# Two transformer layers on eight cores: normalising the first token tiles one by one, earlier requests for the first weights, and zeros on TensorE at the start

## What was changed

`normalise(n)` follows `moments(n)` directly for the tiles 0 to 3, in VectorE's queue, and ScalarE's `turned(n)` is put ahead of `deviation(n + 1)` for the same tiles. The second, third and fourth quarter of Wv are requested after 1, 3 and 4 normalised tiles instead of 3, 4 and 5. GpSimd sets a tile of zeros, and TensorE multiplies it 14 times (128 by 128, by 512 columns) into a PSUM bank before it waits for the first token tile.

```diff
+    ZERO = ar.place("ZERO", [128, 512], BF16, 137 * KB)
...
+    EARLY = 4
...
+        e.memset(ZERO[:, :], 0.0).then_inc(zero, 1)
         for q in range(4):
             if q:
-                e.wait_ge(nrm0, q + 2)
+                e.wait_ge(nrm0, (1, 3, 4)[q - 1])
             e.dma_start(out=WV0[:, q, :, :], in_=Wv0_d[q]).then_inc(d_wv0[q], 16)
...
+        t.wait_ge(zero, 1)
+        for _ in range(14):
+            t.matmul(BK(7), ZERO[:, 0:128], ZERO[:, :], start=True, stop=True)
         t.wait_ge(d_first, 32)
         turn(0)
...
-        moments(0)
-        for n in range(TTILES):
+        for n in range(EARLY):
+            moments(n)
+            normalise(n)
+        moments(EARLY)
+        for n in range(EARLY, TTILES):
             if n + 1 < TTILES:
                 moments(n + 1)
             normalise(n)
...
         deviation(0)
+        turned(0)
         deviation(1)
-        turned(0)
         for u in range(NV):
             if u in TURN_AT:
-                if TURN_AT[u] + 1 < TTILES:
-                    deviation(TURN_AT[u] + 1)
-                turned(TURN_AT[u])
+                n = TURN_AT[u]
+                if n < EARLY:
+                    turned(n)
+                if n + 1 < TTILES:
+                    deviation(n + 1)
+                if n >= EARLY:
+                    turned(n)
             if u:
                 values(u - 1)
```

More of the change, by code:

```diff
@@ L341, in build @@
     d_out = [sem("d_out0"), sem("d_out1")]
+    zero = sem("zero")
     vones, bvb_cp = sem("vones"), sem("bvb_cp")
```

## What the kernel has to compute

```python
x = L0_attn_x                        # (8, 2048, 1024), float32
xn = _layernorm(x)                   # layer 0
s = causal_attention_16_heads(xn, Wq, Wk, Wv, Wo)   # q and k are turned by position (rope)
g = silu(_L0_ffn_ref(xn, w_gate, w_up, w_down))     # hidden size 3072
x = x + s * g
xn = _layernorm(x)                   # layer 1
s = _L1_attn_ref(xn, ...)            # softmax over exp(-squared distance)
g = silu(_L1_ffn_ref(xn, W[ids], b[ids], weights))  # eight adapters, mixed
return x + s * g
```

## Where the time went without the edit

| | |
|---|---|
| median of 3 runs | 1515.74 us (1514.11 to 1516.68) |
| profiled execution | 1514.7 us, span of the slowest core (core 0) 1512.7 us |
| spans of the eight cores | 1512.7, 1504.1, 1511.6, 1501.3, 1501.3, 1508.4, 1498.1, 1511.8 us |
| granted clock of core 0, mean | 0.993 |
| busy on core 0 | TensorE 97%, VectorE 46%, ScalarE 43%, GpSimd 14% |
| chain that ended last | TensorE 91%, DMA 4%, VectorE 2% |

### Its profile

One profiled execution on the slowest core, in us unless ns is written; L12 is line 12 of the kernel. 1 busy time (PEld: TensorE's weight loads), 2 busy tenths in 40 slices (PEclk: granted clock), 3 DMA queues, 4 the chain that ended last, 5 costly groups with the idle time before them and its releaser, 6 DMA issues.

```text
span 1512.7 us, 22789 instructions; the slowest of 8 cores (1498.1 to 1512.7 us)
## 1 busy us (share of the span) xinstructions
PE 1462.5 (97%) x7416; PEld 652.6 (43%) x7416; DVE 698.9 (46%) x1226; ACT 647.7 (43%) x913; POOL 218.5 (14%) x303
## 2 busy tenths in 40 slices
PE   4999999999999999999999998989999999999998
PEld 3643444444444444444444443434444444444443
DVE  4534545555435356465552222456610422455555
ACT  2523454555454544545555443455433023533330
POOL 0101010010011100110101110024300000432230
PEclk9999999999999999999999999999999999999999
DMA  7544555465465655555555596483302101022222
GB/s 181 140 98 78 105 121 119 104 124 112 105 155 119 140 115 116 121 116 106 120 105 92 102 179 142 133 262 118 142 27 33 24 0 56 1 77 80 68 80 87
DMA packets 87552, 158.92 MB, mean 105 GB/s; under 512 B 19528, under 2 KB 27976, under 8 KB 86032
## 3 DMA queue, kind: packets, MB, share of 16 engines
q0 software_dynamic: 28016, 54.54, 23.0%
q1 hardware_dynamic: 58416, 99.76, 21.3%
q10 hardware_dynamic: 1008, 3.18, 0.8%
HBM read 186.53 MB, written 25.43 MB: 140 GB/s over the span
## 4 chain that ended last, share of the span: by engine, by line
PE 91%; DMA 4%; DVE 2%; issue 1%; ACT 1%; POOL 1%; SPq 0%; DVEq 0%; ACTq 0%; POOLq 0%
PE PS L777 22%; PE PS L787 9%; PE PS L711 7%; PE PS L837 7%; PE PS L996 7%; PE PS L966 7%; PE PS L820 5%; PE PS L906 4%; PE PS L939 4%; PE PS L976 4%; PE PS L949 4%; PE PS L690 4%; PE PS L895 3%; PE PS L757 1%; DMA recs<-rc 1%
## 5 line engine op out<-in xcount | busy, mean ns | idle before, releaser
L1362 ACT ACTIVATE ET<-PS,negB 128x1024 bf16<-128x1024 f32 (+1 forms) x320 | 311.8, 1025 | 269.0 <-PE PS L820 268.8
L777 PE MATMUL PS<-XN,WR 128*128 128x512 bf16 x1536 | 358.3, 379 | 2.4 <-DVE mx L1068 1.4
L777 PEld LDWEIGHTS PS<-XN,WR 128*128 128x128 bf16 x1536 | 143.2, 98 | 185.7 <-issue 29.5
L787 PE MATMUL PS<-H,WR 128*128 128x512 bf16 x768 | 181.2, 382 | 6.8 <-DVE WVS L1118 6.1
L1351 ACT ACTIVATE TH<-PS 128x512 f32<-128x512 f32 x128 | 76.3, 597 | 173.3 <-PE PS L777 109.9
L837 PE MATMUL PS<-ET,VX 128*65 128x512 bf16 (+3 forms) x640 | 144.2, 348 | 0.0
L1083 DVE SCALAR_TENSOR_TENSOR PB<-TH,PS 128x512 bf16<-128x512 f32 x96 | 66.0, 688 | 125.7 <-ACT TH L1351 125.5
L711 PE MATMUL PS<-XN,WR 128*128 128x512 bf16 x512 | 119.2, 379 | 1.0 <-ACT VX L1327 0.8
L996 PE MATMUL PS<-ET,VO 128*128 128x512 bf16 x512 | 114.7, 379 | 1.0 <-DVE FT L1274 1.0
L787 PEld LDWEIGHTS PS<-H,WR 128*128 128x128 bf16 x768 | 71.5, 98 | 101.6 <-issue 25.3
L1087 DVE SCALAR_TENSOR_TENSOR H<-PS,PB 128x512 bf16<-128x512 f32 x96 | 66.2, 690 | 69.1 <-PE PS L777 69.1
(11 more groups left out here) (127 smaller groups left out, 1566.2 us busy)
## 6 DMA issues: line engine op xcount, KB each, us to landing
WLAND<-WselT SPq DMA_DIRECT2D x128, 256.0 KB, 3.6
WR<-wgb POOLq DMA_DIRECT2D x48, 256.0 KB, 4.1
WR<-wub POOLq DMA_DIRECT2D x48, 256.0 KB, 4.2
WR<-wdb POOLq DMA_DIRECT2D x48, 256.0 KB, 4.8
XL<-x SPq DMA_DIRECT2D x16, 512.0 KB, 6.6
RB<-recs SPq DMA_DIRECT2D x64, 128.0 KB, 3.7
X<-x1park SPq DMA_DIRECT2D x32, 256.0 KB, 3.8
outT<-X SPq DMA_DIRECT2D x32, 256.0 KB, 2.5
```

Of the source, the lines that this page charges most:

```text
L777: mm = t.matmul(FB(n), W[:, k, :], XN[:, k, ds(hf * 1024 + b * 512, 512)], start=(k == 0), stop=(k == EC - 1))
L787: mm = t.matmul(FB(n), W[:, k, :], H[:, hc, ts(b, 512)], start=(hc == 0), stop=(hc == HCH - 1))
L1362: s.activation(ET[:, g % 2, a, :, c0:512], PS3[:, 2 * a:2 * a + 2, c0:512], AF.Exp, bias=negB[:, 2 * hp + a:2 * hp + a + 1], scale=0.125). ...
```

## Forecast, written ahead of the run

TensorE was taken as the limit over the whole span (97% busy). The terms 4.28 + 1.49 + 2 - 1 = 6.8 us came off 1515.7 us, giving 1509 us, between 1502 and 1514.

## Timing with the edit

New time over old: 0.9986, so close to no change.

The changed kernel takes 1514.05 us in the median, the kernel before 1515.73 us beside it; the ratio is 0.9986, with a 95% interval of 0.9980 to 0.9993. The medians are over all executions, the ratio is over those in which no die ran at a lower clock, so the two differ a little. By the ratio it is 0.14% (2.1 us) faster: less than a third of the 6.8 us forecast. The time is just outside the range, and the change is within the 0.2% that had 0.13 of the chances. The profiled execution has a span of 1512.2 us on its slowest core, which is now core 5 (1499.9 to 1512.2 us over the cores).

A forecast was written before the change was run, and what follows sets the result against it.

The forecast's parts named there:

- The pause for the second quarter of Wv and the products at half clock behind it go: Before and just after 29.96 us on the profiled core: 4.28 us of TensorE idle and 1.49 us of slowed products saved.
- Two microseconds are gained at the first two tiles, one is lost to the slower round: First token tiles: 2 us gained at the first two, 1 us lost as normalising and copying no longer overlap statistics; an estimate.
- the two terms for the pause: Start, at the second quarter of Wv: 4.28 us TensorE idle, and 1.49 us extra in the 16 products that follow.
- TensorE's work after that only moves forward: Everything after the start: with TensorE 97% busy, time lost before its first unbroken stretch reaches the end almost whole; 6.8 us.
- The slowest core should gain what the profile shows: Whole kernel: the slowest cores are those with the Wv pause, so the slowest gains 6.8 us, from 1515.7 to 1509 us.
- The zeros count for nothing: Start, before the first tokens: the products of zeros end some microseconds earlier, so nothing is counted for them.
- The quarters asked for sooner hold back the token tiles: Start: transfers are the true limit, early Wv requests delay tokens, slower round adds 2 to 3 us; near 1518 us; slower 0.05.

## Afterwards

### Why the gain at the start did not reach the end

**The main cause.** The change gains 6.1 us at the start on the latest core and 2.7 us in the mean of the cores, and this is lost between 840 and 1010 us, in the last head pair of layer 0 and the start of layer 1, where TensorE waits for VectorE, which waits for transfers. The stretch from the last head pair to layer 1's attention went from 462.9 to 465.2 us in the mean of the cores: 1.5 us more idle time of TensorE, and 2.2 us more at half its clock. The change speeds up the late cores and leaves the early ones as they were, so two neighbours reach that stretch 1.4 us apart instead of 6.2 us, each counted from its own start. That the distance matters is shown: with the odd cores of the changed kernel delayed by 7 us the stretch fell to 460.3 us, the even cores ended 3.1 us sooner (1501.2 against 1504.3 us in the mean of the timed runs), and the odd ones only 4.8 us later; with all cores delayed alike it stayed at 464.3 us and the kernel was 0.48% slower than the changed one, about the whole delay. That it accounts for all of the 2.3 us by which the change lengthened the stretch is argued from this: the means of single pairs of cores scatter by more than that. The timed runs before and after fit: of two neighbours the later to end gained 1.5 us in the mean (1509.9 to 1508.4 us), and the earlier lost 0.7 us (1501.5 to 1502.2 us).

**"The pause for the second quarter of Wv and the products at half clock behind it go": right.** TensorE's pause of 4.28 us before 29.96 us went (0.44 us are left, waiting for ScalarE's copy), and the products behind it ran at 0.116 us instead of 0.223 us each.

**"Two microseconds are gained at the first two tiles, one is lost to the slower round": wrong in size.** The second tile, tile 1, is normalised at 15.20 us instead of 16.56 us (core 5 after, core 0 before), 1.4 us sooner, but the round of 3.4 to 3.7 us for each tile after it (2.5 us before) uses that up: tile 3 is normalised at 22.27 us instead of 21.66 us. The term was put at +1 us and is -0.6 us. It is not what made the forecast fail: with the two terms for the pause 4.28 + 1.49 - 0.6 = 5.2 us, and core 5 starts its scores 5.4 us before the profiled core of the kernel before (125.1 against 130.5 us).

**"TensorE's work after that only moves forward": the step that failed.** The forecast took time won at the start as won at the end. A delay of all cores by 7.0 us moves the end by 7.3 us (6.4 us in the mean of the cores), so most of a shift that all cores share does arrive; but a lead that only some cores have changes the distance between the cores, and the waits 700 us later depend on that distance. TensorE's waits for VectorE at the gate tiles and the merged weights of that stretch, behind transfers that VectorE waits for, came to 4.8 us a core before, 6.0 us after the change and 2.7 us with the odd cores delayed. The forecast read one core's trace, in which the neighbour is not seen.

**"The slowest core should gain what the profile shows": wrong with it.** The spread of the cores at the first scores fell from 8.5 us (124.0 to 132.5 us) to 2.6 us (123.8 to 126.4 us), but that at the end did not: 1498.1 to 1512.7 us before and 1499.9 to 1512.2 us after. Before, of two neighbours the one that was late at the first scores ended last in every pair; now either may.

**"The zeros count for nothing": right.** They raise the granted clock at 4.7 to 7.4 us, and the clock is at half again by 9.0 to 11.6 us, after TensorE has stood idle for some microseconds; on six of eight cores it came back only at 25 to 28 us. Without them the kernel measured the same ratio, 0.9986. The Trainium skill, "TensorE: Matmul & The Clock Gate", Part 1, says that the throttled state is the default and that activity releases it. The traces agree: the clock rose under the zeros and fell in the idle time after them or, where the first tile came soon enough, just behind that tile.

**"The quarters asked for sooner hold back the token tiles" (the case for the other side, a time near 1518 us): it happened, in part.** With the earlier requests alone, in the old order of the tiles, one core waited 3.09 us for a token tile at 33.54 us. The whole was still 0.9984 of the kernel before (0.9974 to 0.9994), so within the noise the earlier requests alone are worth as much as the whole change.

**A theory that fell.** The first explanation was that the lead is lost at the waits for the parking of the gate and of the merged weights. With those transfers left out, the kernel with the change took 0.9968 of the time of the kernel before, and the one without it 0.9960: the change then gained nothing, although the last head pair took the same time with it and without it (115.4 and 115.6 us). Part of the lead went at the start of layer 1 instead (345.4 against 343.3 us from the last weighted product of layer 0 to the first of layer 1).

**What stays open.** By what neighbouring cores slow each other down is not shown. From 850 to 925 us a core moves 145 to 172 GB/s, and the single transfers hardly differ: the first seven writes of merged weights on each core, 128 KB each, took 11.0 us in the mean in the changed kernel and 10.0 us with the odd cores delayed. The Trainium skill, "HBM Reference", Specifications (TRN2), says that the two cores of a pair share the bandwidth of their memory; no run here shows that this is the way. The odd cores were delayed on the whole chip, so a cause that all cores share is not ruled out, and delaying one pair alone was not tried. Nor does any trace show how far apart the cores start.

### What to carry to other kernels

A gain that reaches only the late cores also brings the cores into step; ask what the next stretch in which the engines wait for transfers does when neighbours arrive in it together, and read the traces of all cores at a few milestones, not only the slowest at the end. Before crediting time won at the start to the end, delay all cores there by a known time, and then every other core: the first tells whether the chain is tight, the second whether distance between cores matters. Waits for transfers late in the program can be worth more than the start: leaving the parking out altogether, which also leaves out part of the computation, was worth 0.40% to the kernel before, against 0.14% for the change. How much of that a different order or another queue would give was not tried.

### What the runs showed of the hardware that was not expected

Cores that work on a sequence each still move each other's time. Delaying every other core by 7 us cut TensorE's waits for VectorE at the gate tiles and merged weights late in layer 0 from 6.0 to 2.7 us a core; delaying all cores alike left them at 5.4 us. The clock makes such waits dearer: on core 5 of the changed kernel, which took 471.8 us from the last head pair to layer 1, TensorE was idle 19.1 us and at half its clock for 17.1 us; on core 4 with the odd cores delayed (455.9 us) it was idle 9.0 us and at half its clock for 3.4 us. A clock granted in full doesn't outlast a pause before the real work: granted in full from 5.8 us and back at half by 9.3 us on core 5, whose last zeros ended at 6.9 us and whose first tokens came at 12.55 us.
